# One engine evicts a Fourier stage's mode phase and the other does routing work there; the routing of each token tile is spread over a quarter of a group, in a fused operator-and-transformer kernel

## The chip, the cores and the metric

One core of a Trainium2 chip runs the whole program. The metric is the device time in microseconds (us) of one execution, less is better. The engines are TensorE (PE in the profile, PEld for its weight loads), VectorE (DVE), ScalarE (ACT), GpSimd (POOL, which here only issues gathers) and SyncE (SP, which issues the other transfers). Each has its own program, executed in order; semaphores tie them together. Everything is fp32.

## The reference

Two networks in a row. The first, called the tower here, is a Fourier neural operator on 64 images of 64x64 pixels and 3 channels:

```
h = layer_norm(x @ fc0_w + fc0_b)
for i in range(4):
    x_ft = rfft2(h)                                  # 32 channels
    out_ft[:, :, :12, :12]  = einsum(x_ft[:, :, :12, :12],  w1[i])   # channel mix per mode
    out_ft[:, :, -12:, :12] = einsum(x_ft[:, :, -12:, :12], w2[i])
    h = layer_norm(irfft2(out_ft) + conv1x1(h)) ; gelu if i < 3
h = gelu(gelu(h @ fc1_w) @ fc2_w) @ fc3_w           # one number per pixel
```

The second takes each image as 64 tokens of width 64: a small causal attention, layer norm, and then a product-key layer. For every token and each of 8 heads two sets of 64 key scores give 16 best each, their sums give the 16 best of the pairs, and the softmax of these 16 weights a sum of 16 rows of a table (keys and values, 128 numbers a row). An attention over the 64 tokens of an image follows, and a last layer norm:

```
scores, idx = top_k(sim, 16)                        # twice, 64 candidates each
final_scores, pk_idx = top_k(score, 16)             # over the pairs
k, v = sum_k softmax(final)[k] * table[ind[k]]
out = softmax(q @ k) @ v @ Wo
```

## The kernel before

**The tower.** The 64 images go in 8 groups of 8 images (`GROUPS`). In a group there are five stages: four Fourier layers and a last one with the three dense layers. A Fourier stage has a step phase and a mode phase. The step phase (`for i in range(STEP_SLOTS)`, 25 steps) takes 16 blocks of 4x128 pixels through a pipeline: a 1x1 convolution on TensorE (L275 or L283, with the inverse transform L284 added), square and copy out of PSUM on ScalarE (L494, L497), row sums and a reciprocal root on VectorE (L623, L641 to L647), the normalized block (L654, VectorE), a transpose (L296), scale and GELU on ScalarE (L504), a transpose back (L303), a copy on VectorE (L662), the transform along the width (L312) and its eviction on ScalarE (L515). The mode phase works on the kept frequencies: `f3` (6 PSUM banks, transform along the height, L407), `mix` (12 banks, the channel mix, L425, 288 small matmuls), `ts` (6 banks, transposes that also join the two halves of the sum over channels, L437), `hi` (6 banks, inverse along the height, L447) and `t3` (8 banks, transposes, L459).

**Who evicts what.** In the mode phase the banks alternate between two rings of two PSUM banks each. ScalarE takes the even numbers (`even`, L560, with its copies at L569, L572, L583, L585, L587), VectorE the odd ones (`odd`, L704; L713, L716, L719, L721, L723). A mix bank has four 32-partition parts whose halves lie at different columns, so it takes four copies of 32x192. `ts` then multiplies each 128x96 piece with one constant (`cbd2`, 128x64) that adds the halves.

**The second network rides on the first.** While the tower works on group g, the same engines work on the 4 token tiles (128 tokens) of group g-1. Their work is cut into named events (class `Ffn`), and every engine's tower program calls `slot()` at the same places: after each of the 25 steps, after some banks of the mode phase (`MODE_SLOTS`, 13 slots), and after each of the 26 steps of the last stage. At a slot an engine executes its part of the events which a table gives that slot. The events of a tile are, in short: `PRE`, the selection (`hT` to `sim0` are small matmuls with ScalarE copies; `A`, `B` and `C` are the three top-16 searches on VectorE, L1239, L1241, L1243; `best`, `index` and `pick0` to `pick2` form the 16 row numbers per head, L1295 to L1322, and the cast at L1325 hands them to GpSimd); `expw` and `norm`, the softmax; then for each head 16 gathers by GpSimd (L1084, two buffers, so a head's gathers start when the sums of the head two before are done), four `scale` events by ScalarE of 4 rows each (L1194), `fold` and `sum` by VectorE (L1338, L1344, L1348); and `POST`, the second attention (TensorE L1138 to L1159, ScalarE's exponentials L1203, VectorE L1353 to L1371).

**What sets the table.** `tile_events` gives each event a due time in units of a quarter of a group (`UNIT`), counted from the tile's own quarter. `slot_ends` turns due times into slots with two sets of weights per kind of slot: `TIME` for `scale`, `fold` and `sum`, `ROOM` for everything else. `timetable` keeps the order within a tile. What is left after the eighth group is in one long slot at the end (`ORDER_T`), called the tail here: there the four tiles of group 7 are finished with no tower beside them.

Of the kernel before, what the change touches and what calls it, by code (L numbers as in the profile page):

```python
# [19 lines left out]
ACT = mybir.ActivationFunctionType  # L20
# [10 lines left out]
BANK = 512  # L31
# [22 lines left out]
CHUNK_MODES = 12  # L54
# [28 lines left out]
def build(nc, c, d, hs, kvd, out):  # L83
# [21 lines left out]
    xs = xg[:, 0:72 * 32]  # L105
    m2 = dk[:, 0:6 * 8 * 48]
    gi = xg
# [7 lines left out]
    def take(n):  # L115
        nonlocal off
        off += n
        return cst[:, off - n:off]

    ident, fw, fh, fhi, fwi, cbd, cbd2 = (take(128), take(96), take(96), take(256), take(256), take(128),  # L120
                                          take(64))
    convT, fc0T = h[:, 0:512], h[:, 512:544]
# [122 lines left out]
    def _(pe):  # L245
# [13 lines left out]
        def stage(kind, g, st, slot):  # L259
# [219 lines left out]
    def _(act):  # L479
# [5 lines left out]
        def stage(kind, g, st, slot):  # L485
# [82 lines left out]
            for n, src in even("f3", N_F3, A_F3):  # L568
                A(f3_dst(xs, n), f3_src(src), ACT.Identity).then_inc(s_aD, 1)  # L569
            for n, src in even("mix", N_MIX, A_MIX):  # L570
                for part in range(4):
                    done = A(mix_dst(m2, n, part), mix_src(src, part), ACT.Identity)  # L572
                if n == 0:
                    dcb = g * LAYERS + st
                    done.then_inc(s_dc, 1)
                    act.wait_ge(s_dcc, 16 * dcb + 16)
                    A(dcs[:, :], dcc[:, 2:3], ACT.Identity, scale=float(PX)).then_inc(s_dc, 1)
                    act.wait_ge(s_dc, 2 * dcb + 2)
                    done = A(m2[0:32, 0:384].rearrange("p (m z) -> p m z", z=48)[:, :, 0], src[0:32, 0:8],
                             ACT.Identity, bias=dcs[:, :])  # L580
                done.then_inc(s_aD, 1)
            for n, src in even("ts", N_TS, A_TS):
                A(ts_dst(ss, n), ts_src(src), ACT.Identity).then_inc(s_aD, 1)  # L583
            for n, src in even("hi", N_HI, A_HI):
                A(hi_dst(ci, n), hi_src(src), ACT.Identity).then_inc(s_aD, 1)  # L585
            for n, src in even("t3", N_T3, A_T3):
                A(gi[0:96, n * BANK:(n + 1) * BANK], src[0:96, :], ACT.Identity).then_inc(s_aD, 1)  # L587

# [15 lines left out]
    def _(dve):  # L604
# [9 lines left out]
        def stage(kind, g, st, slot):  # L614
# [88 lines left out]

            def odd(name, total, b0):  # L704
                for n in range(total):
                    if n % 2 == 1:
                        dve.wait_ge(s_bF, bb + b0 + n // 2 + 1)
                        yield n, b_bank[(b0 + n // 2) % 2]
                    if n in MODE_SLOTS[name]:
                        slot()  # L710
# [3 lines left out]
            for n, src in odd("mix", N_MIX, B_MIX):  # L714
                for part in range(4):
                    last = V.tensor_copy(mix_dst(m2, n, part), mix_src(src, part))  # L716
                last.then_inc(s_bD, 1)
            for n, src in odd("ts", N_TS, B_TS):
                V.tensor_copy(ts_dst(ss, n), ts_src(src)).then_inc(s_bD, 1)  # L719
            for n, src in odd("hi", N_HI, B_HI):  # L720
                V.tensor_copy(hi_dst(ci, n), hi_src(src)).then_inc(s_bD, 1)  # L721
            for n, src in odd("t3", N_T3, B_T3):
                V.tensor_copy(gi[0:96, n * BANK:(n + 1) * BANK], src[0:96, :]).then_inc(s_bD, 1)  # L723

# [22 lines left out]
def f3_src(bank):  # L747
    return bank[:, 0:384].rearrange("p (m z) -> p m z", m=4)


def mix_dst(m2, n, part):
    pair, k12 = n // 4 * 2 + n % 2, n // 2 % 2
    return m2[32 * part:32 * part + 32, pair * 384:(pair + 1) * 384].rearrange("p (m k r) -> p k r m", m=8, k=24)[
        :, CHUNK_MODES * k12:CHUNK_MODES * (k12 + 1)]


def mix_src(bank, part):
    half = part % 2
    return bank[32 * part:32 * part + 32, 0:CHUNK_MODES * 32].rearrange(
        "p (k v r m) -> p v k r m", k=CHUNK_MODES, v=2, r=2)[:, half]  # L760

# [17 lines left out]
def dft_constants():  # L779
# [26 lines left out]
    cbd = np.kron(np.eye(4), np.eye(WIDTH) - 1.0 / WIDTH)  # L806
    cbd2 = np.kron(np.kron(np.eye(2), np.ones((2, 1))), np.eye(WIDTH) - 1.0 / WIDTH)
    pad = lambda m, n: np.concatenate([m, np.zeros((P - m.shape[0], n))], 0) if m.shape[0] < P else m
# [5 lines left out]
def lay_out(a):  # L814
# [17 lines left out]
    for g in range(2):  # L832
# [40 lines left out]
        "h1Tq", "qT", "kT", "s0", "s1", "pT0", "o0", "pT1", "o1", "oT", "res2"]  # L873
POST = [("h1Tq", 1.0), ("qT", 1.1), ("kT", 1.35), ("s0", 1.45), ("s1", 1.55), ("expa", 1.83), ("pT0", 1.87),
        ("o0", 1.9), ("pT1", 1.93), ("o1", 1.96), ("oT", 2.0), ("res2", 2.05), ("ln2", 2.08), ("store", 2.2)]
LINKS = {"ln1": 11, "best": 2, "index": 1, "sub": 1, "norm": 2, "o0": 1, "o1": 1, "ln2": 11}
# [7 lines left out]
def tile_events(tile):  # L884


    first = tile % TILES == 0
    start, end = (-0.15, 0.08) if first else (-0.85, 0.08)
    events = [(start - 0.03, "hin")]
    events += [(start + (end - start) * n / len(PRE), kind) for n, kind in enumerate(PRE)]  # L890
    events += [(0.02, "expw"), (0.06, "norm")] if first else [(-0.17, "expw"), (-0.12, "norm")]
    for u in range(HEADS):
        for p in range(PARTS):
            events.append((0.13 + (u + (p + 1) / PARTS) / HEADS, "scale%d%d" % (u, p)))
        events += [(0.15 + (u + 1) / HEADS, "fold%d" % u), (0.16 + (u + 1) / HEADS, "sum%d" % u)]
    events += [(at, kind) for kind, at in POST]
    return [((tile + TILES) * UNIT + round(at * UNIT), kind, tile) for at, kind in events]
# [526 lines left out]
```

## Time and profile before

| what | us |
|---|---|
| median of 3 runs | 6926.85 |
| lowest, highest | 6919.14, 6928.48 |
| the profiled execution | 6917.17 |
| its span, first to last instruction | 6915.3 |

| engine | busy us | share of the span |
|---|---|---|
| TensorE | 4916.3 | 71% |
| VectorE | 4543.7 | 66% |
| GpSimd | 4080.6 | 59% |
| ScalarE | 3998.5 | 58% |

No engine is busy all the time. The share is a mean over very different stretches: group 0 has no token work in it, in the seven groups after it tower and token work share the engines, and in the tail there is token work alone. The profile is therefore to be read by stretches: a group, in it the step phases and mode phases, and the tail. Busy time in a stretch, the idle time before an instruction and what ended it are the three things to look at. "Granted clock" is TensorE's: 1.0 stands for 2.4 GHz and 0.5 for 1.2 GHz, and a value between them is a mean over the stretch.

### The profile page before, as it was taken

To read this page: it belongs to the slowest core of one execution; us is meant where nothing else is said; L and a number is where in the kernel's file an instruction comes from. 1 tells how busy PE (TensorE), PEld (TensorE's weight loads), DVE (VectorE), ACT (ScalarE), POOL (GpSimd) and SP (SyncE) were. 2 spreads that over 40 slices of the span, in tenths; PEclk is the share of its full clock that TensorE was granted. 3 is DMA by queue.
4 is the path that set the end of the run, shared out by engine and by line. 5 is a ranking of instruction groups with operands and counts; after the bars stand their busy time and mean duration, and the time that the engine had idled before them with its cause. 6 is when DMAs were issued, how large, how long until landed. Compare 5 with 4: busy or idle time off the path is not lost.

```text
span 6915.3 us, 135962 instructions
## 1 busy us (share of the span) xinstructions
PE 4916.3 (71%) x44522; PEld 3840.7 (56%) x44522; DVE 4543.7 (66%) x14790; ACT 3998.5 (58%) x9660; POOL 4080.6 (59%) x4100
## 2 busy tenths in 40 slices
PE   8887778767786877877787778867788677861111
PEld 7864667366663766456663666546664566721111
DVE  5556777577775767576775777667775767764441
ACT  5554566755675656745666556755667456662322
POOL 0002667656674677746675666745776566757775
PEclk9897877867787878867788778867788677885555
DMA  1000222111221122212221222211221112211111
GB/s 40 22 15 28 58 67 64 46 53 56 62 62 42 56 62 61 58 48 57 60 64 41 58 64 60 58 40 55 61 63 55 51 55 60 62 37 51 52 52 42
DMA packets 182081, 362.74 MB, mean 52 GB/s; under 512 B 88000, under 2 KB 90048, under 8 KB 181184
## 3 DMA queue, kind: packets, MB, share of 16 engines
q0 software_dynamic: 131072, 268.70, 14.1%
q1 hardware_dynamic: 50256, 84.79, 3.9%
q8 instruction: 377, 6.18, 0.4%
q14 instruction: 376, 3.08, 0.2%
HBM read 351.10 MB, written 2.10 MB: 51 GB/s over the span
## 4 chain that ended last, share of the span: by engine, by line
PE 33%; DVE 27%; issue 14%; POOL 14%; ACT 11%; DMA 1%; DVEq 1%; ACTq 0%; SPq 0%; POOLq 0%
POOL ffn L1084 14%; PE psum L437 4%; PE psum L312 3%; DVE dk L716 3%; PE psum L425 3%; DVE ffn L1241 3%; PE psum L344 3%; PE psum L296 2%; PE psum L283 2%; ACT ffn L1194 2%; PE psum L447 2%; PE psum L407 2%; PE psum L284 2%; DVE ffn L1344 2%; DVE ffn L1320 2%
## 5 line engine op out<-in xcount | busy, mean ns | idle before, releaser
L1084 POOL DMA_INDIRECT ffn<-in_kv,ffn x4096 | 4080.4, 996 | 2797.9 <-issue 1860.8
L1194 ACT ACTIVATE ffn<-ffn 128x128 f32<-128x128 f32 x4096 | 1300.0, 393 | 823.3 <-DMA ffn<-in_kv,ffn 819.5
L623 DVE TENSOR_REDUCE ssq<-sq 128x16 f32<-128x512 f32 x640 | 437.3, 683 | 467.9 <-ACT yz L497 405.9
L296 PE MATMUL psum<-cst,yz 128*128 128x128 f32 x2560 | 455.5, 306 | 404.0 <-ACT h L504 231.5
L296 PEld LDWEIGHTS psum<-cst,yz 128*128 128x128 f32 x2560 | 322.3, 156 | 694.7 <-issue 404.6
L283 PEld LDWEIGHTS psum<-wconv,h 128*128 128x128 f32 x4096 | 532.2, 201 | 238.4 <-ACT yz L497 165.8
L283 PE MATMUL psum<-wconv,h 128*128 128x128 f32 x4096 | 591.0, 290 | 77.6 <-ACT yz L497 75.0
L494 ACT ACTIVATE sq<-psum 128x512 f32<-128x512 f32 x640 | 379.2, 592 | 420.6 <-PE psum L284 243.0
L312 PE MATMUL psum<-cst,pl 128*128 128x96 f32 x4096 | 578.3, 290 | 1.0 <-DVE pl L662 0.9
L312 PEld LDWEIGHTS psum<-cst,pl 128*128 128x128 f32 x4096 | 549.1, 209 | 5.3 <-issue 3.3
L425 PE MATMUL psum<-xg,wm 32*64 32x32 f32 x18432 | 487.6, 277 | 82.8 <-DVE dk L716 47.4
L284 PE MATMUL psum<-xg,cst 96*128 96x512 f32 x1024 | 543.6, 613 | 0.0
L425 PEld LDWEIGHTS psum<-xg,wm 32*64 32x64 f32 x18432 | 469.1, 204 | 120.6 <-issue 118.6
L1338 DVE TENSOR_TENSOR ffn<-ffn 128x1024 f32<-128x1024 f32 x256 | 313.1, 1223 | 295.1 <-ACT ffn L1194 285.9
L572 ACT ACTIVATE dk<-psum 32x192 f32<-32x192 f32 x768 | 373.3, 486 | 223.2 <-PE psum L425 198.9
L662 DVE COPY pl<-psum 128x512 f32<-128x512 f32 x512 | 351.1, 686 | 222.1 <-PE psum L312 219.0
L716 DVE COPY dk<-psum 32x192 f32<-32x192 f32 x768 | 366.9, 478 | 158.9 <-PE psum L425 122.7
L654 DVE TENSOR_TENSOR yz<-yz,rs 128x512 f32<-128x512 f32 x640 | 437.0, 683 | 4.0
L504 ACT ACTIVATE h<-psum,lnc 128x512 f32<-128x512 f32 x512 | 397.6, 777 | 70.0 <-PE psum L296 66.5
L497 ACT ACTIVATE yz<-psum 128x512 f32<-128x512 f32 x640 | 378.8, 592 | 0.0
L437 PE MATMUL psum<-cst,dk 128*96 128x64 f32 x1536 | 253.7, 368 | 162.7 <-DVE dk L716 132.3
L1176 ACT ACTIVATE ffn<-psum 128x512 f32<-128x512 f32 (+1 forms) x352 | 166.9, 474 | 340.4 <-PE psum L1130 76.7
(145 smaller groups left out, 8923.0 us busy)
## 6 DMA issues: line engine op xcount, KB each, us to landing
wm<-in_modes SPq DMA_DIRECT2D x192, 384.0 KB
ffn<-in_kv,ffn POOLq DMA_INDIRECT x4096
tower<-pl SPq DMA_DIRECT2D x512, 2.0 KB
h<-in_x SPq DMA_DIRECT2D x64, 48.0 KB
ffn<-in_consts SPq DMA_DIRECT2D x1, 1497.0 KB, 8.8
ffn<-tower SPq DMA_DIRECT2D x32, 32.0 KB
out<-ffn SPq DMA_DIRECT2D x32, 32.0 KB, 2.3
cst<-in_consts SPq DMA_DIRECT2D x1, 818.0 KB, 4.4
```

Source lines behind the costliest of these rows:

```text
L283: mm(y[:, j * P:(j + 1) * P], blk, w, start=(j == 0), stop=False, skip_group_check=True)
L284: last = mm(y, fwi[0:96, (r % 2) * P:(r % 2 + 1) * P], gi[0:96, at:at + BANK], start=False, stop=True, skip_group_check=True)
L296: last = nc.tensor.transpose(t_bank[:, j * P:(j + 1) * P], z[:, j * P:(j + 1) * P], ident)
L312: last = mm(a_bank[at % 2][:, j * 96:(j + 1) * 96], p[:, j * P:(j + 1) * P], fw, start=True, stop=True)
L425: last.append(mm(out, wm[rows, w0:w0 + 64], xs[rows, x0:x0 + 32], start=True, stop=True))
L437: last = mm(out[0:96, m * 64:(m + 1) * 64], m2[:, at:at + 96], cbd2, start=True, stop=True)
L504: A(pixel_run(h, i // 8, i), t_bank.rearrange("p (j x) -> p j x", x=P), fn, scale=lnc[:, 0:1], bias=lnc[:, 1:2]).then_inc(s_h, 1)
L623: V.tensor_reduce(ssq[:, b * 64 + (i % 4) * 16:b * 64 + (i % 4 + 1) * 16], sq[:, (i % 2) * BANK:(i % 2 + 1) * BANK].rearrange("p (a c) -> ...
L654: V.tensor_tensor(z, z, r, ALU.mult).then_inc(s_z, 1)
L716: last = V.tensor_copy(mix_dst(m2, n, part), mix_src(src, part))
L1084: self.nc.gpsimd.indirect_dma_start(out=self.gb[:, at:at + 128], out_offset=None, in_=self.d["kv"], in_offset=bass.IndirectOffsetOnAxis(ap ...
L1194: last = A(row, row, ACT.Identity, scale=self.wt[:, n * TOPK + k:n * TOPK + k + 1])
```

## The change

Three edits.

1. In the mode phase ScalarE evicts all banks of both rings (`ring` in its program takes the place of `even`), and VectorE evicts none: its mode phase is `slot()` calls alone. 
2. A mix bank leaves PSUM in two copies of 128x192, one for each half, instead of four of 32x192. The halves are no longer packed by partition, so the middle buffer `m2` doubles (six pieces of 128x768, two of them in the unused end of `xg`), and `ts` joins the halves by two accumulating matmuls where there was one.
3. The table. The selection of every tile has the due times 0.04 to 0.88 of its quarter (before, -0.85 to 0.08 for three tiles of four and -0.15 to 0.08 for the first), gathers and sums come 0.84 of a quarter later than before, and `POST` 0.77 to 0.9 later. The `ROOM` weights move selection into the mode phase: step slots fall from 1.0 to 0.3 (0.2 to 0.1 where the reciprocal root is), drain slots from 2.0 to 1.5, and `f3` and `hi` rise from 0.7 to 3.0, `t3` to 2.5, `ts` from 0.5 to 5.0.

```diff
-    m2 = dk[:, 0:6 * 8 * 48]
+    m2 = [dk[:, k * 768:(k + 1) * 768] for k in range(4)] + [xg[:, 2304 + k * 768:3072 + k * 768] for k in range(2)]
...
                 for m in range(4):
-                    at = n * 384 + m * 96
-                    last = mm(out[0:96, m * 64:(m + 1) * 64], m2[:, at:at + 96], cbd2, start=True, stop=True)
+                    for half in range(2):
+                        at = half * 384 + m * 96
+                        last = mm(out[0:96, m * 64:(m + 1) * 64], m2[n][:, at:at + 96],
+                                  cbd2[:, half * 64:(half + 1) * 64], start=(half == 0), stop=(half == 1))
...
-            def even(name, total, a0):
+            def ring(name, total, a0, b0):
                 for n in range(total):
                     if n % 2 == 0:
                         act.wait_ge(s_aF, ab + a0 + n // 2 + 1)
-                        yield n, a_bank[(a0 + n // 2) % 2]
+                        yield n, a_bank[(a0 + n // 2) % 2], s_aD
+                    else:
+                        act.wait_ge(s_bF, bb + b0 + n // 2 + 1)
+                        yield n, b_bank[(b0 + n // 2) % 2], s_bD
                     if n in MODE_SLOTS[name]:
                         slot()
...
-                for part in range(4):
-                    done = A(mix_dst(m2, n, part), mix_src(src, part), ACT.Identity)
+                for half in range(2):
+                    done = A(mix_dst(m2, n, half), mix_src(src, half), ACT.Identity)
...
-            for n, src in odd("f3", N_F3, B_F3):
-                V.tensor_copy(f3_dst(xs, n), f3_src(src)).then_inc(s_bD, 1)
...
+            for name in MODE_SLOTS:
+                for _ in MODE_SLOTS[name]:
+                    slot()
...
-    first = tile % TILES == 0
-    start, end = (-0.15, 0.08) if first else (-0.85, 0.08)
+    start, end = 0.04, 0.88
     events = [(start - 0.03, "hin")]
     events += [(start + (end - start) * n / len(PRE), kind) for n, kind in enumerate(PRE)]
-    events += [(0.02, "expw"), (0.06, "norm")] if first else [(-0.17, "expw"), (-0.12, "norm")]
+    events += [(0.65, "expw"), (0.69, "norm")]
...
-            events.append((0.13 + (u + (p + 1) / PARTS) / HEADS, "scale%d%d" % (u, p)))
-        events += [(0.15 + (u + 1) / HEADS, "fold%d" % u), (0.16 + (u + 1) / HEADS, "sum%d" % u)]
+            events.append((0.97 + (u + (p + 1) / PARTS) / HEADS, "scale%d%d" % (u, p)))
+        events += [(0.99 + (u + 1) / HEADS, "fold%d" % u), (1.0 + (u + 1) / HEADS, "sum%d" % u)]
...
-ROOM = slot_ends(1.0, 2.0, 0.2, {"f3": 0.7, "mix": 3.5, "ts": 0.5, "hi": 0.7, "t3": 0.7}, (1.0, 1.5, 2.0))
+ROOM = slot_ends(0.3, 1.5, 0.1, {"f3": 3.0, "mix": 3.0, "ts": 5.0, "hi": 3.0, "t3": 2.5}, (1.0, 1.5, 2.5))
```

The table of events is best seen in what the engines get. First VectorE at the start of the second layer's mode phase in the body of the loop over groups (`xg<-psum` and `dk<-psum` are evictions of `f3` and `mix` banks, MAX and MAX_INDEX belong to a search of the selection, the TENSOR_TENSOR of 128x1024 is `fold`). Before:

```order
L713 COPY xg<-psum 128x4x96
L707 REGISTER_ALU
L716 COPY dk<-psum 32x24x8 x4
L1267 REGISTER_ALU
L1239 MAX ffn<-ffn 128x8 x8
L1212 REGISTER_ALU
L707 REGISTER_ALU
L716 COPY dk<-psum 32x24x8 x4
L1337 REGISTER_ALU
L1338 TENSOR_TENSOR ffn<-ffn 128x1024
L1241 MAX_INDEX ffn<-ffn 128x8 x8
```

And in the change, in the same mode phase:

```order
L1258 CAST ffn<-ffn 128x128
L1253 REGISTER_ALU
L1225 MAX ffn<-ffn 128x8 x8
L1198 REGISTER_ALU
L1323 REGISTER_ALU
L1324 TENSOR_TENSOR ffn<-ffn 128x1024
L1336 REGISTER_ALU
L1339 TENSOR_TENSOR ffn<-psum,ffn 128x512
L1342 TENSOR_REDUCE ffn<-ffn 128x4
L1227 MAX_INDEX ffn<-ffn 128x8 x8
```

Between two searches nothing of the tower stands on VectorE any more, and nothing of the tower waits for a search by way of VectorE's queue there.

Second, ScalarE at the end of the third layer's step phase, in the change (`cw<-psum` is the eviction of a step, `dk<-psum` that of the transposes after every eighth step, L1180 is `scale`, and L1162 copies of small matmuls):

```order
L506 ACTIVATE h<-psum,lnc 128x4x128
L511 REGISTER_ALU
L517 ACTIVATE cw<-psum 128x4x12x4
L1157 REGISTER_ALU
L1162 ACTIVATE ffn<-psum 128x512
L1177 ISA
L1180 ACTIVATE ffn<-ffn 128x128 x16
L511 REGISTER_ALU
L517 ACTIVATE cw<-psum 128x4x12x4
L1180 ACTIVATE ffn<-ffn 128x128 x4
```

The 16 instructions in a row are the four `scale` events of a tile's first head. Their slot is the slot in which the same tile's `pick2` ends, that is, in which VectorE hands the row numbers to GpSimd. At the same place before, ScalarE had two such events behind the end of a `pick2` in the second layer, and none in the third.

## Rows read from the trace of the kernel before

**Rows 1.** Windows, group 0: length; busy PE, PEld, DVE, ACT, POOL; clock; DMA share, GB/s.

```profile
235.30:298.70 63.40, 60.24 (x440) 50.45 (x439) 41.40 (x97) 37.46 (x71) 0.00 (x0) 1.00 0.06 20
298.70:344.40 45.70, 39.43 (x730) 36.94 (x731) 19.75 (x36) 20.44 (x39) 0.00 (x0) 0.70 0.10 28
...
453.30:586.30 133.00, 110.45 (x574) 45.19 (x573) 56.38 (x163) 78.35 (x136) 0.00 (x0) 0.94 0.01 4
```

**Rows 2.** The same view, group 4: step and mode phases of four layers, then the last stage.

```profile
2971.00:3092.30 121.30, 80.47 (x479) 71.83 (x475) 94.34 (x354) 63.50 (x156) 52.41 (x53) 0.70 0.15 42
3092.30:3153.80 61.50, 43.65 (x743) 40.37 (x743) 48.15 (x226) 32.08 (x81) 41.06 (x43) 0.64 0.24 68
3153.80:3256.40 102.60, 75.47 (x500) 62.20 (x499) 73.85 (x167) 63.26 (x162) 57.28 (x57) 0.87 0.17 49
3256.40:3323.10 66.70, 51.43 (x766) 46.17 (x767) 43.57 (x196) 35.06 (x87) 45.05 (x48) 0.62 0.24 66
3323.10:3416.20 93.10, 73.46 (x488) 60.11 (x486) 79.70 (x220) 63.84 (x161) 64.85 (x59) 0.91 0.20 56
3416.20:3480.50 64.30, 49.40 (x771) 44.78 (x772) 37.23 (x136) 35.02 (x87) 48.20 (x50) 0.68 0.25 71
3480.50:3568.20 87.70, 71.01 (x478) 57.58 (x476) 79.23 (x278) 64.79 (x162) 67.28 (x68) 0.94 0.22 64
3568.20:3619.60 51.40, 43.31 (x751) 41.18 (x751) 33.54 (x63) 32.96 (x82) 36.97 (x36) 0.67 0.25 72
3619.60:3769.50 149.90, 119.45 (x606) 50.30 (x605) 76.87 (x215) 107.84 (x237) 99.89 (x103) 0.90 0.18 49
```

**Rows 3.** What TensorE and ScalarE waited for in group 4: us, times, longest.

```profile
PE psum L296 <- ACT h L504: 33.2, 14, 14.1
...
PE psum L437 <- DVE dk L716: 22.0, 4, 9.7
...
ACT ffn L1194 <- DMA ffn<-in_kv,ffn: 49.9, 17, 15.0
```

**Rows 4.** Timeline, ScalarE, second layer's step phase of group 4: the first scale events after new indices.

```profile
3230.58 1.28 ACT L1194 ACTIVATE ffn<-ffn 128x128 f32<-128x128 f32 x4 [14.96 <-DMA ffn<-in_kv,ffn]
3235.46 1.28 ACT L1194 ACTIVATE ffn<-ffn 128x128 f32<-128x128 f32 x4 [3.60 <-DMA ffn<-in_kv,ffn]
```

**Rows 5.** Groups of instructions by line: count, busy us, mean ns, idle us before.

```profile
L1084 POOL DMA_INDIRECT ffn<-in_kv,ffn x4096 | 4080.4, 996 | 2797.9 <-issue 1860.8 <-DVE ffn L1325 670.7 <-DVE ffn L1348 266.5
...
L572 ACT ACTIVATE dk<-psum 32x192 f32<-32x192 f32 x768 | 373.3, 486 | 223.2 <-PE psum L425 198.9 <-issue 16.8
L716 DVE COPY dk<-psum 32x192 f32<-32x192 f32 x768 | 366.9, 478 | 158.9 <-PE psum L425 122.7 <-issue 10.7 <-DVE ffn L1239 8.4
...
L585 ACT ACTIVATE dk<-psum 128x512 f32<-128x512 f32 x96 | 77.3, 805 | 132.2 <-PE psum L447 132.2
...
L587 ACT ACTIVATE xg<-psum 96x512 f32<-96x512 f32 x128 | 72.3, 587 | 43.4 <-PE psum L459 43.4
```

**Rows 6.** Timeline of a ts bank set in group 0, TensorE; windows over ts and t3 there.

```profile
323.69 7.91 PE L437 MATMUL psum<-cst,dk 128*96 128x64 f32 x48 [2.14 <-ACT dk L572]
...
323.70:332.20 8.50, 7.94 (x49) 7.78 (x49) 1.26 (x3) 1.14 (x3) 0.00 (x0) 0.50 0.00 0
...
340.80:344.50 3.70, 3.70 (x35) 3.70 (x36) 2.11 (x4) 2.27 (x4) 0.00 (x0) 1.00 0.02 4
```

**Rows 7.** The end of the tower (L356); window, first and last gather of the tail.

```profile
L356 PE MATMUL psum<-z2x,cst x160: 592/616/1059, 508.0 to 6185.5; 128*32 128x512 f32 x160
...
6186.00:6915.00 729.00, 119.79 (x439) 92.50 (x435) 283.94 (x1180) 211.62 (x681) 497.09 (x512) 0.50 0.17 47
...
6225.97 0.94 POOL L1084 DMA_INDIRECT ffn<-in_kv,ffn  x1 [43.21 <-DVE ffn L1325]
...
6877.86 0.94 POOL L1084 DMA_INDIRECT ffn<-in_kv,ffn  x1 [0.30 <-issue]
```

**Rows 8.** What GpSimd waited for in group 4.

```profile
POOL ffn L1084 <- DVE ffn L1325: 97.2, 4, 55.0
```

More of the change, by code:

```diff
@@ L120, in build @@
     ident, fw, fh, fhi, fwi, cbd, cbd2 = (take(128), take(96), take(96), take(256), take(256), take(128),
-                                          take(64))
+                                          take(128))
     convT, fc0T = h[:, 0:512], h[:, 512:544]
@@ L563, in even @@
                         act.wait_ge(s_aF, ab + a0 + n // 2 + 1)
-                        yield n, a_bank[(a0 + n // 2) % 2]
+                        yield n, a_bank[(a0 + n // 2) % 2], s_aD
+                    else:
+                        act.wait_ge(s_bF, bb + b0 + n // 2 + 1)
+                        yield n, b_bank[(b0 + n // 2) % 2], s_bD
                     if n in MODE_SLOTS[name]:
                         slot()
-            for n, src in even("f3", N_F3, A_F3):
-                A(f3_dst(xs, n), f3_src(src), ACT.Identity).then_inc(s_aD, 1)
-            for n, src in even("mix", N_MIX, A_MIX):
-                for part in range(4):
-                    done = A(mix_dst(m2, n, part), mix_src(src, part), ACT.Identity)
+            for n, src, done_sem in ring("f3", N_F3, A_F3, B_F3):
+                A(f3_dst(xs, n), f3_src(src), ACT.Identity).then_inc(done_sem, 1)
+            for n, src, done_sem in ring("mix", N_MIX, A_MIX, B_MIX):
+                for half in range(2):
+                    done = A(mix_dst(m2, n, half), mix_src(src, half), ACT.Identity)
                 if n == 0:
@@ L578, in stage @@
                     act.wait_ge(s_dc, 2 * dcb + 2)
-                    done = A(m2[0:32, 0:384].rearrange("p (m z) -> p m z", z=48)[:, :, 0], src[0:32, 0:8],
+                    done = A(m2[0][0:32, 0:384].rearrange("p (m z) -> p m z", z=48)[:, :, 0], src[0:32, 0:8],
                              ACT.Identity, bias=dcs[:, :])
[L581 to L587, printed above, removed]
+                done.then_inc(done_sem, 1)
+            for n, src, done_sem in ring("ts", N_TS, A_TS, B_TS):
+                A(ts_dst(ss, n), ts_src(src), ACT.Identity).then_inc(done_sem, 1)
+            for n, src, done_sem in ring("hi", N_HI, A_HI, B_HI):
+                A(hi_dst(ci, n), hi_src(src), ACT.Identity).then_inc(done_sem, 1)
+            for n, src, done_sem in ring("t3", N_T3, A_T3, B_T3):
+                A(gi[0:96, n * BANK:(n + 1) * BANK], src[0:96, :], ACT.Identity).then_inc(done_sem, 1)
         def tower(g, slots):
@@ L702, in stage @@
                 slot()
[L704 to L710, printed above, removed]
-            for n, src in odd("f3", N_F3, B_F3):
-                V.tensor_copy(f3_dst(xs, n), f3_src(src)).then_inc(s_bD, 1)
[L714 to L723, printed above, removed]
+            for name in MODE_SLOTS:
+                for _ in MODE_SLOTS[name]:
+                    slot()
         def tower(g, slots):
@@ L748, in f3_src, with mix_dst, mix_src @@
     return bank[:, 0:384].rearrange("p (m z) -> p m z", m=4)
-def mix_dst(m2, n, part):
+def mix_dst(m2, n, half):
     pair, k12 = n // 4 * 2 + n % 2, n // 2 % 2
-    return m2[32 * part:32 * part + 32, pair * 384:(pair + 1) * 384].rearrange("p (m k r) -> p k r m", m=8, k=24)[
+    return m2[pair][:, half * 384:(half + 1) * 384].rearrange("p (m k r) -> p k r m", m=8, k=24)[
         :, CHUNK_MODES * k12:CHUNK_MODES * (k12 + 1)]
[L757 to L760, printed above, removed]
+def mix_src(bank, half):
+    return bank[:, 0:CHUNK_MODES * 32].rearrange("p (k v r m) -> p v k r m", k=CHUNK_MODES, v=2, r=2)[:, half]
 def ts_dst(ss, n):
@@ L806, in dft_constants @@
     cbd = np.kron(np.eye(4), np.eye(WIDTH) - 1.0 / WIDTH)
-    cbd2 = np.kron(np.kron(np.eye(2), np.ones((2, 1))), np.eye(WIDTH) - 1.0 / WIDTH)
+    halves = [np.kron(np.eye(2), np.eye(2)[:, [r]]) for r in range(2)]
+    cbd2 = np.kron(np.concatenate(halves, 1), np.eye(WIDTH) - 1.0 / WIDTH)
     pad = lambda m, n: np.concatenate([m, np.zeros((P - m.shape[0], n))], 0) if m.shape[0] < P else m
@@ L873 @@
         "h1Tq", "qT", "kT", "s0", "s1", "pT0", "o0", "pT1", "o1", "oT", "res2"]
-POST = [("h1Tq", 1.0), ("qT", 1.1), ("kT", 1.35), ("s0", 1.45), ("s1", 1.55), ("expa", 1.83), ("pT0", 1.87),
-        ("o0", 1.9), ("pT1", 1.93), ("o1", 1.96), ("oT", 2.0), ("res2", 2.05), ("ln2", 2.08), ("store", 2.2)]
+POST = [("h1Tq", 1.9), ("qT", 2.0), ("kT", 2.2), ("s0", 2.3), ("s1", 2.4), ("expa", 2.65), ("pT0", 2.69),
+        ("o0", 2.73), ("pT1", 2.77), ("o1", 2.81), ("oT", 2.85), ("res2", 2.88), ("ln2", 2.91), ("store", 2.97)]
 LINKS = {"ln1": 11, "best": 2, "index": 1, "sub": 1, "norm": 2, "o0": 1, "o1": 1, "ln2": 11}
```

## The prediction, made before the changed kernel ran

> **What bounds the kernel now.** I read the windows of a group without token work first, since they show what the tower costs by itself [rows 1]. A step phase takes 63.4 us, of which TensorE is busy 60.2; a mode phase takes 45.7 with TensorE busy 39.4; the last stage takes 133.0. So the bare tower is bound by TensorE. Group 4, with token work beside it, goes from 2971.0 to 3769.5, 798.5 us [rows 2]. Groups 1 to 7 take (6186 - 586) / 7 = 800 us each by the last stage's end in group 0 [rows 1] and the last L356 [rows 7]; group 4 stands for them. Its four step phases take 121.3, 102.6, 93.1 and 87.7 us and its mode phases 61.5, 66.7, 64.3 and 51.4. In the step phases VectorE is busy 94.3, 73.9, 79.7 and 79.2 us, 78 to 90% in three of four, and TensorE stands idle 41, 27, 20 and 17 us. The waits tell why [rows 3]: TensorE waits for ScalarE's h 33.2 us, 14.1 of them at one place, where ScalarE itself waits for gathers; and in `ts` it waits 22.0 us, 9.7 at once, for VectorE's mix evictions, which stand behind a search. In the mode phases of the first two layers VectorE is busy 48.2 and 43.6 us against 19.8 in the bare one. Nothing but in-order queues and token work separates 798.5 us from the bare tower.
>
> The tail is bound by GpSimd: it has 512 gathers of a steady 1.25 us (the first starts at 6226.0, the last at 6877.9; 652.8 us for four tiles, 163.2 a tile) inside 729 us, with 40 us before the first and 36.5 behind the last [rows 7].
>
> **Step phases: VectorE's selection leaves them.** By the event table, selection and `POST` work of VectorE in the four step phases falls from about 130 us a group to about 52 (searches of 8 instructions, one-hot steps of 1.2 to 1.8 us); the rest goes to the mode phases, where VectorE loses its evictions. Worth at most what TensorE idles there, 104 us [rows 2] less the 3 us a phase it idles bare [rows 1]: 92. Of these some 44 are ScalarE's waits for gathers (the four phases' part of 49.9 [rows 3]), which I price next; 48 are left. All would come back only if ScalarE's token work disturbed nothing, and it stays. I take 39 of them, because the fourth layer's phase, with no gather wait to speak of, is at 87.7 with VectorE at 79.2, and VectorE now comes to 60 to 75, below TensorE's 71 to 75. Ends: 24 and 48.
>
> **Gather waits: one place gets worse.** A tile's first `scale` after its indices waited 15.0 us and the second, 4.9 later, 3.6 more [rows 4]; GpSimd supplies four rows in 4 x 1.25 = 5.0 us. Before, two such events share the slot with the end of the selection in the second layer. In the changed table four do so in the third layer: 15.0 + 3 x 3.6 = 26, and the next head's first follows at 3.6. For the tile of the fourth layer two do (15 + 4), and for the other two tiles the scales come two and four slots later (0 to 5). Sum some 50, as now, but 12 of it in the mode phase: the step phases save 11 and the mode phases pay as much. The first layer's 11.7 us in which ScalarE waits for `sub` go with the squeezed first tile, inside the 39 above. Step phases: -39 - 11 = -50 a group.
>
> **Mode phases.** VectorE's 12.1 us of evictions a stage for mix (366.9 / 32, 0.48 each [rows 5]) and its others leave; the 22 + 7 us that TensorE waited for them a group go. ScalarE's mix cost stays: 24 copies at 0.486, if a 128x192 copy takes what a 32x192 one takes, which I assume, the columns being equal. With f3, `hi` and `t3` ScalarE has some 29 us of evictions a stage (20.4 before [rows 1]), below TensorE's 45.7. At `t3`, 8 x 0.587 [rows 5] against 3.7 us for the phase: 1 us more. `ts` doubles: 48 records took 7.91 us at clock 0.50 [rows 6], so 24 more matmuls cost 7.9 us a stage at most, if nothing hides them and the clock stays; `t3` runs at 1.00 after some 12 us of dense work, so a longer `ts` lifts the clock earlier for `hi`. No row prices that; ends 0 and 7.9, I take 4. VectorE then has some 58 us of token work in the first mode phase, 51 in the second, 35 and 36 in the others, so the first two stay at 62 and 63, the third comes to 58 and the last, with its gather wait, to 64: 247 against 243.9, +3 a group.
>
> **Last stage.** 149.9 us against 133.0 bare; ScalarE is busy 107.8 [rows 2]. The first tile's selection, now squeezed in its last five slots, is spread: -8, ends 0 and -15. In group 0, where it is nearly all the token work there is, -12.
>
> **Groups.** -50 + 3 - 8 = -55, so 745 us; six groups give -330. Group 1 also loses the sums and gathers of its first quarter (there is no earlier tile now): -65. Group 0 pays for `ts`, 4 x 4, less 12: +4.
>
> **The tail gets a fifth tile.** Gathers start 0.84 of a quarter later, so the last tile of group 6's tokens is gathered in the tail. Its indices are ready four slots before the tower ends, and one head's gathers (16 x 1.25 = 20 us) fit there. The selection of the next tile, which now leaves GpSimd idle for 40 us, runs beside them. So 5 x 163.2 - 20 + 36.5 = 832 against 729: +104 (ends +90 and +125).
>
> **Sum.** 6917 - 330 - 65 + 4 + 104 = 6630 on the profiled execution; the median of the runs shown lies 10 above it: 6640 us. The turning point: the change loses if a group gains less than 104 / 7 = 15 us.
>
> **Rivals.**
> *More comes back.* If VectorE was behind ScalarE's waits too, step phases fall to TensorE's busy time and the groups to 715: -85 x 7 + 108, some 6430 us. For it: the fourth phase at 79 of 87.7 us of VectorE. Against: ScalarE has 63 to 65 us of each step phase, all of which stays. Chance 0.12.
> *The mode phase becomes ScalarE's.* 38 banks pass through one queue, each with a wait for TensorE in front, and token copies between. If each costs 0.4 us beyond its copies, ScalarE has 29 + 15 + 20 (token work) = 64 us and a mode phase comes to some 68: +28 a group, 6850 us with the same in group 0. For it: 20 us of token work in each [rows 2]. Against: four PSUM banks are in flight, and in group 0 a `ts` bank is out 0.4 us after its matmul. The Trainium skill, TensorEngine Tiling (Array Packing), section "PSUM Bottleneck", says to use both ScalarE and VectorE for PSUM evacuation; this change does the reverse, and by that rule this rival would be the forecast. Chance 0.14.
> *Gathers hold ScalarE (slower than before).* ScalarE stands in front of its `scale` at the end of the third layer's steps, and h, `cw` and all mode evictions stand behind it. GpSimd is idle 97.2 us a group for want of indices [rows 8]; a group 55 us shorter brings its 640 us of gathers close to 745, and a lag made in one tile is then not made up in the next. If ScalarE waits 50 us a group more than the 50 assumed, a group gains 5 and the tail decides: 6917 - 35 + 108, near 7000 us. It decides from 40 us more a group. Chance 0.08.
> *It does not do what it says:* TensorE still waits for searches, since `sim1` and the softmax make ScalarE wait for VectorE; then only the tail's price and half the gain are left, within 0.5% of now. Chance 0.04.
>
> **Numbers.** A measurement of this kernel can tell 0.2%, 14 us. My forecast, from 6490 to 6790 by its own ends, has 0.62. Range 6460 to 6880: it takes in the mode rival, and leaves out the slower one and most of the first. Faster 0.87, same 0.03, slower 0.10.
>
> **What would show it.** Right: groups near 745 us by the last-stage ends; no VectorE waits before `ts`; `ts` 12 to 16 us long; one ScalarE wait for gathers of about 15 and three near 4 in the third layer; 640 gathers after the tower's end and the tail near 830. Wrong: mode phases above 68 with ScalarE busy over 55 in each; ScalarE's gather waits over 90 us a group; a first mode phase that ends with TensorE waiting for VectorE's `sub`; mix copies of 128x192 slower than 0.49 us.

## The result and the profile after

The changed kernel takes 7098.4 us (median of 4 runs, 7085.7 to 7110.3) against 6924.7 for the kernel before: a ratio of 1.0251, interval 1.0231 to 1.0271, slower by 2.5%. I had forecast 6640 us and 0.10 for slower. The profiled execution took 7085.7 us with a span of 7083.6.

The windows of group 4 of the changed kernel, with the columns of [rows 2]: step and mode phases of the four layers, the last stage, and behind them the tail.

```profile
2985.60:3079.60 94.00, 75.98 (x450) 68.12 (x447) 57.60 (x139) 59.65 (x149) 72.34 (x72) 0.75 0.23 67
3079.60:3138.60 59.00, 53.80 (x815) 50.58 (x815) 41.04 (x239) 39.51 (x109) 40.77 (x43) 0.68 0.24 69
3138.60:3224.90 86.30, 70.79 (x479) 58.14 (x477) 60.92 (x134) 60.95 (x150) 64.34 (x64) 0.92 0.21 63
3224.90:3298.10 73.20, 66.72 (x819) 60.77 (x820) 35.85 (x232) 36.29 (x94) 44.76 (x47) 0.56 0.21 60
3298.10:3411.00 112.90, 72.26 (x477) 58.80 (x476) 70.96 (x165) 65.50 (x163) 57.23 (x58) 0.81 0.15 45
3411.00:3482.80 71.80, 63.73 (x836) 57.71 (x837) 21.46 (x125) 37.97 (x98) 42.12 (x44) 0.63 0.20 58
3482.80:3577.20 94.40, 73.57 (x453) 58.71 (x452) 73.94 (x249) 64.20 (x163) 61.29 (x59) 0.89 0.19 55
3577.20:3668.40 91.20, 64.12 (x849) 57.44 (x850) 26.02 (x94) 40.32 (x103) 50.18 (x54) 0.63 0.19 53
3668.40:3803.90 135.50, 112.39 (x593) 46.49 (x591) 99.09 (x334) 107.86 (x239) 77.15 (x77) 0.95 0.14 41
6233.00:7083.00 850.00, 141.94 (x513) 108.56 (x509) 318.27 (x1295) 252.49 (x814) 619.38 (x639) 0.50 0.17 50
```

Against [rows 2], by the lengths in the second column: the step phases go from 404.7 to 387.6 us, the mode phases from 243.9 to 295.2, the last stage from 149.9 to 135.5. Group 4 takes 818.3 us instead of 798.5. The tail goes from 729 to 850 [rows 7]. Of the 168 us by which the span grew, 121 are the tail's and 47 lie before it. Group 4 is the worst of its kind: counted from one group's first matmul to the next one's, groups 2 to 7 grow by 10 us each on average, where I had forecast 55 less; group 1 falls by 17 instead of 65, and group 0 grows by 5. The change did relieve VectorE: in the step phase of the first layer it is busy 61% of the time instead of 78%, in the mode phases of the last two 30 and 29% instead of 58 and 65%. But ScalarE, in whose queue all evictions of the mode phase now stand, waits. What it waited for in group 4 (us in total, times, longest; the second row is the wait for the doubled `ts`):

```profile
ACT ffn L1180 <- DMA ffn<-in_kv,ffn: 92.8, 39, 12.2
ACT cw L588 <- PE psum L438: 52.7, 24, 3.0
```

The gathers cost it 92.8 us where they cost 49.9 [rows 3]. The worst place is the third layer's step phase, 112.9 us against 93.1. Near its end ScalarE stands before four `scale` events, in the timeline:

```profile
3385.39 1.28 ACT L1180 ACTIVATE ffn<-ffn 128x128 f32<-128x128 f32 x4 [12.20 <-DMA ffn<-in_kv,ffn]
3390.41 1.28 ACT L1180 ACTIVATE ffn<-ffn 128x128 f32<-128x128 f32 x4 [3.74 <-DMA ffn<-in_kv,ffn]
3395.36 1.28 ACT L1180 ACTIVATE ffn<-ffn 128x128 f32<-128x128 f32 x4 [3.66 <-DMA ffn<-in_kv,ffn]
3400.34 1.28 ACT L1180 ACTIVATE ffn<-ffn 128x128 f32<-128x128 f32 x4 [3.71 <-DMA ffn<-in_kv,ffn]
3401.53 0.31 ACT L517 ACTIVATE cw<-psum 128x192 f32<-128x192 f32 x1
```

And TensorE at the same time: it can't start the next width transform, since the bank that it needs is emptied by the L517 that stands behind the four `scale` events.

```profile
3401.89 2.02 PE L312 MATMUL psum<-cst,pl 128*128 128x96 f32 x8 [22.23 <-ACT cw L517]
```

This is the piece of ScalarE's order shown ahead of the prediction, the 16 instructions in a row. The eviction that TensorE waits for takes 0.31 us; it stands behind 23.3 us of waits (12.20 + 3.74 + 3.66 + 3.71).

### The profile page after: what moved, and what is told of

The parts are those of the page before. It is cut to its first block, busy times and chain, and to the rows that moved or that the text cites. A ratio compares the mean times of both kernels' runs of the same rounds, so it can differ in the third digit from the quotient of the medians.

```text
span 7083.6 us, 138287 instructions
## 1 busy us (share of the span) xinstructions
PE 5185.0 (73%) x46058; PEld 4103.5 (58%) x46058; DVE 3910.0 (55%) x13606; ACT 4125.5 (58%) x10076; POOL 4060.3 (57%) x4100
## 4 chain that ended last, share of the span: by engine, by line
PE 36%; POOL 26%; issue 15%; ACT 11%; DVE 10%; DMA 2%; DVEq 0%; ACTq 0%; POOLq 0%; SPq 0%
POOL ffn L1070 26%; PE psum L438 7%; PE psum L425 4%; PE psum L407 3%; ACT ffn L1180 2%; PE psum L312 2%; PE psum L283 2%; PE psum L449 2%; PE psum L344 2%; PE psum L296 2%; PE psum L284 2%; DMA ffn<-in_kv,ffn 1%; PE psum L323 1%; PE psum L336 1%; PE psum L303 1%
## 5 line engine op out<-in xcount | busy, mean ns | idle before, releaser
L1180 ACT ACTIVATE ffn<-ffn 128x128 f32<-128x128 f32 x4096 | 1300.5, 394 | 1168.9 <-DMA ffn<-in_kv,ffn 1168.5
L296 PEld LDWEIGHTS psum<-cst,yz 128*128 128x128 f32 x2560 | 307.5, 149 | 510.0 <-issue 369.2
L296 PE MATMUL psum<-cst,yz 128*128 128x128 f32 x2560 | 433.6, 295 | 217.7 <-ACT h L506 127.6
L438 PE MATMUL psum<-cst,dk 128*96 128x64 f32 x2048 | 335.7, 368 | 34.4 <-ACT xg L577 34.4
L438 PEld LDWEIGHTS psum<-cst,dk 128*96 128x96 f32 x2048 | 330.1, 279 | 40.0 <-ACT xg L577 36.4
L303 PE MATMUL psum<-cst,h 128*128 128x128 f32 x2048 | 338.0, 291 | 18.3 <-ACT h L506 9.8
L1225 DVE MAX8 ffn<-ffn 128x8 f32<-128x64 f32 (+1 forms) x1536 | 206.0, 206 | 241.5 <-ACT ffn L1162 231.8
```

What stands on the lines that cost most here:

```text
L296: last = nc.tensor.transpose(t_bank[:, j * P:(j + 1) * P], z[:, j * P:(j + 1) * P], ident)
L303: last = nc.tensor.transpose(b_bank[i % 2][:, j * P:(j + 1) * P], blk, ident)
L438: last = mm(out[0:96, m * 64:(m + 1) * 64], m2[n][:, at:at + 96], cbd2[:, half * 64:(half + 1) * 64], start=(half == 0), stop=(half == 1))
L1180: last = A(row, row, ACT.Identity, scale=self.wt[:, n * TOPK + k:n * TOPK + k + 1])
```

## The experiments

Unless said otherwise each was timed in three rounds beside the kernel before, whose median lay between 6924.5 and 6931.6 us. Theory 1, formed on the trace above, is that the new table brings a tile's indices too late for its first `scale` events and that the loss comes in where ScalarE stands before them. ("Indices" are the row numbers that the selection hands to GpSimd.) Its rival was that one queue for all evictions is the loss.

**code_only and table_only: each half of the change.** The first is the changed code with the old `tile_events`, `POST` and `ROOM`, the second the code before with the new ones:

```diff
-    start, end = 0.04, 0.88
+    start, end = (-0.15, 0.08) if first else (-0.85, 0.08)
...
-            events.append((0.97 + (u + (p + 1) / PARTS) / HEADS, "scale%d%d" % (u, p)))
+            events.append((0.13 + (u + (p + 1) / PARTS) / HEADS, "scale%d%d" % (u, p)))
```

> The changed evictions with the old table. Theory 1 (the new table makes ScalarE wait for gathers, 93 us a group against 50): without it the doubled ts costs some 7.7 x 32 = 246 us and the waits of TensorE for VectorE's evictions come back as gain, some 30 x 7 = 210; 6920 to 6990 us. Theory 2 (one queue for all evictions is what costs): 7050 us or more, mode phases of the four layers over 270 us a group. Gather waits about 50 us a group by both.

Measured: 6986.1 us, ratio 1.009 (1.007 to 1.0111). In its group 4 the four mode phases come to 246.8 us (59.1, 64.7, 65.3, 57.7) against 243.9, and ScalarE waits 38.4 us for gathers. TensorE's wait for the mix evictions ahead of `ts`, 22.0 us before [rows 3], is 4.7:

```profile
PE psum L438 <- ACT xg L577: 4.7, 3, 1.6
```

So one queue for all evictions doesn't make the mode phase longer by more than 3 us a group, with the doubled `ts` in it. The rival theory falls. TensorE is busy for 220.7 us of these 246.8, the sum of the four windows:

```profile
sum 246.80, PE 220.69 PEld 205.29 DVE 89.30 ACT 140.62 POOL 171.93; mean PE 55.17 PEld 51.32 DVE 22.32 ACT 35.16 POOL 42.98
```

> The new table with the evictions of before. Theory 1: the tail of 833 us (+104) and gather waits near 90 us a group stay, so slower than before, 7050 us or more; selection packed into the mode phases now stands in front of VectorE's own evictions, so mode phases of 280 us a group and more, 7150 to 7250 us in all. Theory 2: the table alone costs the tail only, 7000 to 7030 us.

Measured: 7085.2 us, ratio 1.0219 (1.02 to 1.0239). Its tail is 849 us, its mode phases 299 us, its gather waits 77.2 us in group 4. That is slower than before, as theory 1 wanted, and above the 7030 us of theory 2, but 65 us below the range that I had given theory 1, and the gather waits are 13 us below the 90. The price of the table on the old code is about 160 us; the whole change costs 174.

**before_ts_twice: the doubled ts by itself.**

```diff
-                    last = mm(out[0:96, m * 64:(m + 1) * 64], m2[:, at:at + 96], cbd2, start=True, stop=True)
+                    for _ in range(2):
+                        last = mm(out[0:96, m * 64:(m + 1) * 64], m2[:, at:at + 96], cbd2, start=True, stop=True)
```

> The kernel before with each ts matmul issued twice (the second writes the same result again), no other edit. It prices the doubling by itself: 7.7 us a stage at clock 0.50, 32 stages, 246 us if all is on the path, 7170 us. As code_only, which doubles ts too, is at 6986, the evictions' move alone would then be worth 180 us or more. If TensorE's waits for VectorE's mix evictions cover part, 7080 us.

Measured: 7197.5 us, ratio 1.0388 (1.037 to 1.0405). That is 272.6 us for 32 stages, 8.5 a stage: all of it is on the path. In group 0 the time from the start of `ts` to the start of `hi` goes from 8.5 to 16.1 us in the changed kernel too. code_only does the same `ts` work and takes 211 us less: that is what taking the mode evictions off VectorE, with two wide mix copies for four narrow ones, brings under the old table. Under that table the doubled `ts` eats all of it and some 60 us more.

**ts_single: the changed kernel with one ts matmul per piece.**

```diff
-                    for half in range(2):
+                    for half in range(1):
                         at = half * 384 + m * 96
...
-                                  cbd2[:, half * 64:(half + 1) * 64], start=(half == 0), stop=(half == 1))
+                                  cbd2[:, half * 64:(half + 1) * 64], start=True, stop=True)
```

> The changed kernel with the second of the two accumulating ts matmuls left out, so half of the sum over channels is missing from its output. If ts is on the path everywhere, 7.7 us x 32 stages = 246 us less, 6850 us. Theory 1 says that where gathers hold ScalarE (mode phases of the third and fourth layer) the time saved turns into longer gather waits: 100 to 180 us less, 6920 to 7000 us.

Measured: 6867.2 us, ratio 0.991 (0.9887 to 0.9933), 231 us less than the changed kernel. Most of the 246 comes back; my expectation that gather waits would take 70 to 150 of it was wrong. ScalarE's gather waits in group 4 are 85.9 us, against 92.8 with the double work; over groups 1 to 7 their mean is 92 against 87. The output lacks half of the sum over channels.

**sel_early: the selection earlier, no other edit.**

```diff
-    start, end = 0.04, 0.88
+    start, end = 0.02, 0.72
```

> The changed kernel with the selection due from 0.02 to 0.72 of the quarter instead of 0.04 to 0.88, gathers and sums as they are. Theory 1: ScalarE's waits for gathers fall from 93 us a group to under 40, and seven groups give back 40 to 55 us each: 6720 to 6830 us; the third layer's step phase falls from 113 to under 95 us and the fourth's mode phase from 91 to under 75. Theory 2: the same evictions and matmuls, so 7050 to 7100 us.

Measured: 6651.5 us, ratio 0.9592 (0.9571 to 0.9613), 68 us below the range of theory 1, so the indices cost more than I had put on them. Groups are at 751 us, the third layer's step phase at 80.4 us, the fourth's mode phase at 77.7 (I expected under 75), the tail at 841. ScalarE's gather wait in group 4:

```profile
ACT ffn L1180 <- DMA ffn<-in_kv,ffn: 22.1, 17, 3.6
```

One line, with the number of matmuls, vector instructions and gathers unchanged, is worth 447 us. The seven groups make about 425 of it, the tail 9. The line also moves VectorE's selection work between the phases; sel_mid and one_tile bear on which of the two it is.

**sel_mid: half way.** `start, end = 0.03, 0.80`.

> The changed kernel with the selection due from 0.03 to 0.80, half way to sel_early. The end of a tile's selection then shares a slot with two scale events in the third layer, not four. Theory 1: the time goes with the gather waits, some 55 us a group, 6800 to 6880 us, the third layer's step phase near 97 us. If the gain were the spreading of VectorE's work and not the indices, it would be the mean of 7098 and 6651 at best, 6875, with the third layer's step phase above 105.

Measured: 6903.6 us (8 runs), ratio 0.9975 (0.9965 to 0.9986), 24 us above the range of theory 1. The third layer's step phase is at 106.0 us, and "above 105" was the sign that I had given to the other reading, the spreading of VectorE's work. By the expectation as written theory 1 missed here. Its windows, the `scale` event that waits longest, and TensorE behind it:

```profile
3193.00:3299.00 106.00, 71.22 (x478) 58.74 (x476) 67.43 (x142) 65.51 (x163) 58.39 (x57) 0.86 0.16 47
...
3273.25 1.28 ACT L1180 ACTIVATE ffn<-ffn 128x128 f32<-128x128 f32 x4 [12.32 <-DMA ffn<-in_kv,ffn]
...
3285.30 1.08 PE L296 MATMUL psum<-cst,yz 128*128 128x128 f32 x4 [21.74 <-ACT h L506]
```

Not two but three `scale` events wait in a row there, 12.3, 3.8 and 3.6 us, and TensorE stands 21.7 us behind them. So the error was in how many events come too early. The trace speaks against the other reading: VectorE's busy time in the phase (71.0 us in the changed kernel, 67.4 here, 63.7 in one_tile) has made half of its way, while the length (112.9, 106.0, 80.1) has made a fifth of it; the gather waits (26.9, 19.7, 0) go with the length. The fourth mode phase went from 91.2 to 82.9.

**one_tile: the early selection for the second tile of a group alone.**

```diff
-    start, end = 0.04, 0.88
+    start, end = (0.02, 0.72) if tile % TILES == 1 else (0.04, 0.88)
```

> The changed kernel with the early selection (0.02 to 0.72) for the second tile of each group alone, whose indices came in the slot of four scale events. If a late index costs where it is late, the third layer's step phase falls from 113 to 85 us and its gather wait of 27 us goes, and nothing else gains more than a few us: 28 to 35 us a group, 6860 to 6900 us. If the loss were the total of VectorE's work in the step phases, it would stay above 7000 us.

Measured: 6823.4 us, ratio 0.9861 (0.9841 to 0.988), 275 us less than the changed kernel and 37 below the expected range. This is the sharpest test. The third layer's step phase, and the fourth's mode phase, in its windows:

```profile
3191.90:3272.00 80.10, 68.61 (x477) 56.68 (x476) 63.66 (x137) 64.54 (x164) 60.79 (x58) 0.94 0.22 64
...
3432.30:3525.50 93.20, 67.07 (x849) 59.76 (x850) 28.93 (x96) 40.36 (x103) 50.01 (x53) 0.60 0.19 52
```

The first falls from 112.9 to 80.1, the second, whose tile was left late, stays at 93.2 (91.2). ScalarE's gather waits fall by 30 us:

```profile
ACT ffn L1180 <- DMA ffn<-in_kv,ffn: 62.5, 27, 9.1
```

A late tile costs about as much as ScalarE stood still: 26.9 us of gather wait in that phase in the changed kernel, none here, for 32.8 us of length. TensorE's clock there rises from 0.81 to 0.94 with the stop gone. Group 4 gets 46 us back; 6.6 of them are in the second layer's mode phase and some in the fourth's step phase, and why was not looked into. Over groups 2 to 7 the mean is 40 us a group, 33 of it in the third layer's step phase.

**old_evict_early: the early table on the old evictions.** `before` with sel_early's table.

> The evictions and the ts of before, with the table of sel_early (selection due 0.02 to 0.72). Theory 1 (late indices were the loss): its gather waits fall too, from 77 us a group in table_only to under 30, so 60 us a group come back and it is at 6650 to 6750 us. If the eviction move is what makes the early table pay, since searches packed into the mode phase block VectorE's evictions, it stays above 6850 us.

Measured: 6821.3 us, ratio 0.9845 (0.9828 to 0.9861), 70 us above the range of theory 1 and below what the other reading wanted. Gather waits are 20.5 us in group 4, as in sel_early, but mode phases are at 308.9 us against 274.4, and TensorE waits again for VectorE's mix evictions:

```profile
PE psum L437 <- DVE dk L716: 21.0, 3, 8.8
```

Both matter: with indices in time the eviction move is worth 6821.3 - 6651.5 = 170 us, doubled `ts` included; with late indices it is worth nothing (7085.2 against 7098.4).

**early_ts_single.** sel_early with the edit of ts_single.

> sel_early with the second ts matmul left out (half of the sum over channels is missing). With the gather waits gone the saved 7.7 us a stage have nothing to turn into but the end: 32 x 7.7 = 246 us less than sel_early, 6410 us. If GpSimd is near its limit (640 us of gathers in a 720 us group) half of it comes back as waits: 6530 us.

Measured: 6496.6 us, ratio 0.9383 (0.9364 to 0.9403), 155 us less than sel_early. Between the two expectations: gather waits rise from 22.1 to 44.1 us in group 4, so here part of the time saved does turn into waits for GpSimd, whose 640 us of gathers stand against groups of 731. Here too half of the sum over channels is left out.

**sel_066, shifted and shift_12: how far it goes.** sel_066 ends the selection at 0.66. The other two bring gathers, sums and `POST` forward as well, by 0.17 with a selection from 0.00 to 0.60, and by 0.12 with one from 0.02 to 0.60.

> sel_early with the selection due to 0.66 instead of 0.72. The third tile's slack for its first scale grows by three slots; its remaining waits in the fourth layer come from GpSimd's buffers, not from indices: 6630 to 6680 us, no clear difference to sel_early. More than 40 us less would say that indices were still late there.

Measured: 6631.7 us, ratio 0.959 (0.9564 to 0.9615), no clear difference to sel_early, as expected.

> Selection due from 0.00 to 0.60, gathers, sums and POST 0.17 of a quarter earlier than in sel_early. The tail starts with 0.17 of a tile more behind it: 20 to 30 us less there. In the third tile two scale events share the slot with the end of the selection again: 10 to 20 us a group more. 6630 to 6740 us.

Measured: 7053.7 us, ratio 1.0176 (1.0159 to 1.0193), 300 us above the range. The tail is at 814 us as meant, but a group takes 810 and more, 62 more than sel_early in group 4. Of these, 25 are in the first layer's step phase and 13 in the fourth's; most of the rest is in the first three mode phases. In the fourth's step phase ScalarE waits 14.9 us for a gather and TensorE 20.3 behind it. In the first layer's the first tile's selection now starts before the tower's rows of the group before have come back, and TensorE stands in front of its first matmul:

```profile
3000.70 0.39 PE L1096 MATMUL psum<-cst,ffn 128*64 128x128 f32 x1 [6.77 <-DMA ffn<-tower]
```

> Selection due 0.02 to 0.60, gathers, sums and POST 0.12 of a quarter earlier than in sel_early, with no two scale events in the slot in which a selection ends, and a start that does not come before the tower's output. The tail is 20 us shorter by the gathers done before it. If groups stay at 750 us: 6630 us. If they go above 780 us as in shifted, it was not the late start there that cost, but the denser selection.

Measured: 6760.7 us, ratio 0.9769 (0.9753 to 0.9786), between the two cases of the expectation and at neither. Groups 2 to 7 take 757 to 774 us, some 10 to 24 more than in sel_early, and the tail 821, 20 less, as meant. Of the 38 us that group 4 regains on shifted, 20 are in the first layer's step phase, where the start had come too early. The two runs differ in three things, the start, the density of the selection and 0.05 of a quarter in the gathers, and what each costs was not separated. Of all runs with the whole output, sel_early and sel_066 are the fastest, 4.1% below the kernel before.

## Why the prediction was wrong

The forecast of 6630 us for the profiled execution was 456 us too low: 389 of them lie in groups 2 to 7, 48 in group 1, 17 in the tail and 1 in group 0. So the error lies in what a group does.

**The tail was right.** I had 832 us for 729 before; it measured 850. Five tiles pass at 163 us each. The 18 us are the one head that I let GpSimd fetch before the tower's end: 639 of the 640 gathers fall behind it, and the first starts at 6231.2, since here too its indices come later than I had them.

**The last stage was right in group 4.** 142 forecast, 135.5 measured: spreading the first tile's selection pays. But the 133.0 us of [rows 1] that I called bare are not: as I said myself, the first tile's selection stands in it. Without it group 0's last stage takes 113 us up to the next group's first matmul where it took 137, 24 less and not 12. Group 0's +4, measured +5, came out by luck: its mode phases cost 28 us more and not 16, and the last stage gave as much more back.

**Gather waits: the step that failed.** I wrote "Sum some 50, as now". It was 92.8 in group 4, and 75 to 97 in the others. The two stops that I had priced were right: in the third layer 26 us forecast and 26.9 measured, with one wait of 12.2 and then four near 3.7, and for the tile of the fourth layer 19 forecast and 19.4 measured, in the mode phase, where I had put 12 of it. What I put at 0 to 5 us a tile for the others measured 15.3 in the first layer's step phase, 14.3 in the second's and 16.5 in the fourth's, in waits of 4.8 us at most. So the gather waits of the four step phases did not fall by 11 us but rose by 29, from 43.8 to 73.0, and the step phases came to 387.6 where I had 355. The lag in the fourth layer's step phase is not the echo of the stop before it: with that stop gone, in one_tile, it is still 12.8, and in sel_early 13.0, while the first two layers' fall to 0.9 and 7.5 with earlier indices. Its cause stays open.

The rival with this mechanism, "Gathers hold ScalarE", had 0.08. It put the turn at 40 us a group above the 50, and measured were 43 above. Its time, near 7000 against 7098, was too short, because it took `ts` at 4 us a stage as the forecast did, and the tail at 108. one_tile and sel_early show the mechanism: without the late indices groups are at 751 us and the kernel at 6651.5. That I had 745 and 6640 is in part luck: in sel_early's group 4 the step phases come to 337 us and the mode phases to 274, where I had 355 and 247.

**The doubled ts was mis-sized.** I took 4 us a stage between ends of 0 and 7.9, on the ground that a longer dense stretch lifts the clock for `hi`. It measured 7.7 in the mode phase and 8.5 in before_ts_twice over the whole run: the upper end. In the changed kernel's fourth layer the granted clock over `ts` is 0.50 from first to last, as in [rows 6], and so it is in group 0, where `hi` behind it takes 8.2 us in place of 8.6:

```profile
337.90:354.00 16.10, 15.59 (x96) 15.43 (x97) 0.00 (x0) 2.28 (x6) 0.00 (x0) 0.50 0.01 1
354.00:362.20 8.20, 7.30 (x24) 5.84 (x24) 0.00 (x0) 4.86 (x6) 0.00 (x0) 0.77 0.00 0
```

That is some 15 us a group more than forecast. It does not explain the mode phases, though: code_only pays it in full and has 246.8, since leaving VectorE's queue brought back as much more than I had counted.

**Mode phases: a second step that failed.** Forecast 247, measured 295.2. code_only has 246.8 with the same evictions and the same `ts`, so neither is the reason: the new table is. "The mode phase becomes ScalarE's" is not what happened: three of the four phases are above its 68 us, but ScalarE is busy 36 to 40 us in each, not over 55. Of the 48 us, 28 are TensorE's own busy time, 248.4 against 220.7. The table packs the first stretch of a tile's selection into the mode slots, and I had priced that for VectorE and put it at nothing for TensorE: the records of token matmuls in group 4's mode phases go from 109, in the kernel before and in code_only, to 214, and their time from 30 to 48 us; the rest is mostly `f3` at a lower clock. The idle time grew by 21 us, all of it in the fourth phase. There the late tile's gathers hold ScalarE for 10.24 us in front of a mix eviction, and TensorE behind it:

```profile
3605.29 2.78 PE L425 MATMUL psum<-xg,wm 32*64 32x32 f32 x96 [10.34 <-ACT dk L577]
```

Between `ts` and `hi` it then waits 3.30 us for VectorE's layer norm. The two parts were not separated by a run; sel_early, with 0.5 us of gather wait in the fourth mode phase, still has 77.7 us there, 14 more than my 64, and its four come to 274. The advice of the Trainium skill to evict with both engines (TensorEngine Tiling (Array Packing), section "PSUM Bottleneck") was my rival with 0.14. The runs decide against it in this mode phase: one engine does all 38 banks and code_only's mode phases grow by 3 us, doubled `ts` included. Where the selection stood in front of the evictions in VectorE's queue, ScalarE alone was the faster evictor.

**VectorE's relief was real, and it was hidden.** With the indices in time the eviction move is worth 170 us, doubled `ts` paid (old_evict_early against sel_early).

## What to carry to other kernels

Moving the evictions to the idle engine, doubled `ts` paid, lost some 60 us under the old table, changed nothing under the new one, whose late indices held that engine's queue, and gained 170 us with early indices: what such a move is worth depends on what else stands in the queue. When a table of due times uses one time base for the producer (here `ROOM`) and another for the consumer (`TIME`), list for each unit the slots between the last producer and the first consumer, and compare them with the latency that the trace shows (12 to 15 us for the first gather event, 5 for each next); zero slots there cost 33 us a group in the third layer, on every engine behind. When work moves into a phase, price its matmuls too, above all where TensorE is busy nine tenths of the phase. And price a doubled matmul at the clock of the stretch it stands in, at full, before counting on anything that lifts it.

## What the hardware showed that I had not expected

The granted clock of the same `ts` work differs with what stands ahead of it. In sel_066 the third layer's `ts` of group 4 runs at 0.96 and takes 9.7 us, the second layer's at 0.50 takes 16.0:

```profile
3219.30:3229.00 9.70, 9.70 (x105) 9.55 (x104) 3.33 (x26) 4.49 (x14) 7.23 (x8) 0.96 0.20 56
3070.30:3086.30 16.00, 15.65 (x97) 15.43 (x96) 14.99 (x86) 2.87 (x10) 9.08 (x9) 0.50 0.14 38
```

Ahead of the fast one, TensorE alternates the last mix banks with small matmuls of the token work, without a gap in the timeline:

```profile
3209.00 2.08 PE L1116 MATMUL psum<-ffn 128*128 128x256 f32 x4
3211.01 2.79 PE L425 MATMUL psum<-xg,wm 32*64 32x32 f32 x96
3213.72 1.11 PE L1124 MATMUL psum<-cst,ffn 128*128 128x128 f32 x4
3214.76 2.79 PE L425 MATMUL psum<-xg,wm 32*64 32x32 f32 x96
3217.48 2.08 PE L1116 MATMUL psum<-ffn 128*128 128x256 f32 x4
3219.35 2.89 PE L438 MATMUL psum<-cst,dk 128*96 128x64 f32 x28
```

Behind mix phases of 32-row matmuls alone the granted clock was 0.50 (1.2 GHz) [rows 1, 6]; here full-array matmuls stood between them, the clock was still 0.50 over them, and it was at 0.96 when `ts` ran. They are not enough by themselves: in sel_early's third layer two such groups stand at the same place, but TensorE then waits 1.64 us, and `ts` ran at 0.50 and took 15.6 us:

```profile
3218.70:3234.30 15.60, 15.58 (x97) 15.59 (x98) 0.54 (x4) 2.83 (x9) 5.97 (x7) 0.50 0.12 31
```

Which of the two, the full-array matmuls or the missing gap, made the difference was not tested, nor whether it can be had in every stage.

A copy of 128x192 out of PSUM took ScalarE 508 ns, one of 32x192 took 486 [rows 5]: four times the partitions cost 22 ns more, so two wide copies did replace four narrow ones at half the cost. The size alone does not set that time: the step phase's eviction L517, also 128x192 out of PSUM, takes 328 ns. What makes the difference was not tested.
